# A Mamba layer between two FP4 feed-forward layers: h tiles, head and tail rearranged, and softplus's rounding term made by ScalarE and GpSimd

**Trace summary.** The page is one execution under the profiler, slowest core; times in us unless marked ns, Lnnn a source line. Parts: engine busy times, 40 slices in busy tenths (PEclk is TensorE's granted clock), DMA queues, the critical chain, the costliest instruction groups (busy, mean ns, idle before and its releaser), DMA issues. The chain is left out here.

```text
span 772.1 us, 9673 instructions
## 1 busy us (share of the span) xinstructions
PE 585.5 (76%) x3095; PEld 450.7 (58%) x3095; DVE 677.3 (88%) x1013; ACT 522.6 (68%) x1167; POOL 534.7 (69%) x382
## 2 busy tenths in 40 slices
PE   2667676878777879698878789687988788866675
PEld 1345555565555657576666567475766676646444
DVE  7536999999899989999998999899999999999742
ACT  3647868776757677767767677668677686774453
POOL 4333878687667868868686778778687887868432
PEclk9799999889988979898999979898999999988786
DMA  3006143333221513332332514233333234330000
GB/s 85 1 7 210 55 166 135 105 112 116 80 104 57 172 60 113 120 112 100 107 96 79 156 54 152 83 112 115 101 105 120 74 110 149 118 133 1 7 14 14
DMA packets 30063, 73.58 MB, mean 95 GB/s; under 512 B 3291, under 2 KB 13628, under 8 KB 30012
## 3 DMA queue, kind: packets, MB, share of 16 engines
q1 hardware_dynamic: 29024, 72.53, 28.5%
q10 hardware_dynamic: 988, 0.43, 0.2%
HBM read 70.33 MB, written 2.62 MB: 94 GB/s over the span
## 5 line engine op out<-in xcount | busy, mean ns | idle before, releaser
L378 POOL TENSOR_TENSOR hC<-hs,BC 128x1024 f32<-128x1024 f32 x128 | 346.4, 2710 | 85.4 <-DVE hs L746 85.1
L746 DVE TENSOR_TENSOR_SCAN hs<-dA_ps,dBx 128x512 f32<-128x512 f32 x192 | 229.0, 1206 | 0.7
L473 ACT ACTIVATE dA_ps<-dt,negA 128x255 f32<-128x255 f32 x384 | 166.5, 471 | 64.4 <-DVE hs L746 64.2
L726 DVE TENSOR_TENSOR dBx<-BC,dtx_ps 128x1024 f32<-128x1024 f32 x128 | 153.1, 1196 | 0.0
L912 PE MATMUL y_ps<-ident,hC 128*128 128x128 f32 x1024 | 140.2, 286 | 13.9 <-POOL hC L378 13.8
L912 PEld LDWEIGHTS y_ps<-ident,hC 128*128 128x128 f32 x1024 | 125.4, 149 | 27.5 <-POOL hC L378 17.1
L746 DVE TENSOR_TENSOR_SCAN hs<-dA_sb,dBx 128x512 f32<-128x512 f32 x64 | 79.4, 1260 | 0.0
L370 POOL TENSOR_TENSOR h_xn<-h_q,h_sc 128x704 f32<-128x704 f32 (+1 forms) x22 | 42.6, 1934 | 48.8 <-DVE h_q L651 48.8
L926 PE MATMUL f_ps<-wguT,xqT 128*128 128x352 f32 x64 | 34.2, 626 | 48.3 <-ACT xc L532 47.8
L1050 PE MATMUL f_ps<-wdT,hqT 128*128 128x128 f32 (+1 forms) x384 | 60.3, 297 | 13.7 <-ACT hqT L509 13.7
L972 PE MATMUL a_ps<-nT,inT 128*128 128x256 f32 x256 | 65.6, 414 | 0.0
(11 more groups left out here) (152 smaller groups left out, 1213.8 us busy)
## 6 DMA issues: line engine op xcount, KB each, us to landing
BC<-bc_rows SPq DMA_DIRECT2D x64, 1024.0 KB, 5.6
fx<-in_L_attn_x_dram SPq DMA_DIRECT2D x16, 128.0 KB, 2.1
out_dram<-yo SPq DMA_DIRECT2D x16, 128.0 KB, 1.9
bc_rows<-bc SPq DMA_DIRECT2D x16, 32.0 KB, 1.5
in_raw<-in_L_attn_in_proj_w_dram ACTq DMA_DIRECT2D x1, 256.0 KB
sg<-in_L_ffn_w_down_dram SPq DMA_DIRECT2D x1, 176.0 KB, 3.8
sg<-in_L_ffn_w_gate_dram SPq DMA_DIRECT2D x1, 128.0 KB, 3.5
sg<-in_L_ffn_w_up_dram SPq DMA_DIRECT2D x1, 128.0 KB, 4.0
```

The source lines that it names most:

```text
L378: nc.gpsimd.tensor_tensor(hC[b][:], hs[b][:], C.unsqueeze(2).to_broadcast([P, CN, NH, L]), ALU.mult).then_inc(S["hC_ok"], 1)
L473: last = nc.scalar.activation(dst[:, hh, 1:L], dt[p][:, hh, 1:L], ACT.Exp, scale=negA[:, hh, s:s + 1])
L726: nc.vector.tensor_tensor(dBx[c % 2][:], BC[g][:, 0, at:at + CN, :].unsqueeze(2).to_broadcast([P, CN, NH, L]), dtx_ps[:].unsqueeze(1).to_b ...
L746: nc.vector.tensor_tensor_scan(hs[s][:, j].rearrange(flat), dA.rearrange(flat), dBx[c % 2][:, j].rearrange(flat), 0.0, ALU.mult, ALU.add). ...
```

**Timings so far.**

| what | before |
|---|---|
| time, median of 3 runs | 774.78 us (772.04 to 775.85) |
| profiled execution: its time | 773.9 us |
| profiled execution: its span | 772.1 us |
| VectorE busy | 677.3 us, 88% |
| TensorE matmul busy | 585.5 us, 76% |
| GpSimd busy | 534.7 us, 69% |
| ScalarE busy | 522.6 us, 68% |
| VectorE busy in the stretch 105 to 650 us | 517.03 of 545 us |
| VectorE busy in the stretch 725 to 772 us | 17.88 of 47 us |
| same instruction (the largest magnitudes of h, L808) in two iterations in the middle | 381.94 us and 425.29 us |

**Reference program.**

```python
x = x + 0.5 * ffn(layernorm(x))      # x: 16 sequences x 256 tokens x 128
x = x + mamba(layernorm(x))
x = x + 0.5 * ffn(layernorm(x))
# ffn: q() rounds every block of 16 numbers to an FP4 grid and scales back
h = silu(q(x) @ q(w_gate).T) * (q(x) @ q(w_up).T)       # 352 wide
y = q(h) @ q(w_down).T
# mamba: 256 channels, 16 states, 4 taps
xi, z = split(x @ in_proj.T);  xc = silu(conv(xi) + b)
dt = softplus(dt_raw * dt_w + dt_b)       # dt_raw, B, C = xc @ x_proj.T
state[t] = exp(dt[t] * A) * state[t-1] + dt[t] * xc[t] * B[t]
y[t] = sum over states of state[t] * C[t], + xc * D
out = (y * silu(z)) @ out_proj.T
```

**Patch.** Four things are changed together.

1. Softplus's lost term. ScalarE writes 1 + e into SBUF (it was PSUM) and subtracts one in a further instruction; GpSimd subtracts e. VectorE's instruction is gone.
2. The h tiles of the full iterations. VectorE does the first after the dBx chunk that it preceded, and the second after the multiplication by SiLU(z) and one more scan. TensorE signals gate and up products by semaphores of their own; for the second tile the gate product waits for SiLU(z) alone, and the up product for xc.
3. The head (i = -1). The convolution comes before the z projection, the gate and up products of the second tile come earlier, in the banks of `y_ps` and `dtx_ps`, the softplus sum comes before the down projection, and dt, the first exp(dt A) and the first scan before the residual and its statistics.
4. The tail (i = 15 to 18). The last scan comes before the rounding of h, the last multiplication by C before other GpSimd work, and the gate and up products of the last tiles are made an iteration earlier, in the banks of `dA_ps`; ScalarE loads fewer function tables.

```diff
+                    if c == 0 and k.drained:
+                        hC_chunk(k, -1)
...
+                    if c == 6 and k.prep:
+                        pool.wait_ge(S["sp_kept"], preps(i))
+                        nc.gpsimd.tensor_tensor(sp_lost[:], sp_lost[:], sp_exp[:], ALU.subtract).then_inc(S["sp_lost"], 1)
...
-                    nc.scalar.activation(a_ps[:], sp_exp[:], ACT.Identity, bias=1.0).then_inc(S["sp_one"], 1)
+                    nc.scalar.activation(sp_lost[:], sp_exp[:], ACT.Identity, bias=1.0).then_inc(S["sp_one"], 1)
                     nc.scalar.activation(sp_ln[:], sp_exp[:], ACT.Ln, bias=1.0).then_inc(S["sp_ln"], 1)
+                    act.wait_ge(S["sp_one"], pr)
+                    nc.scalar.activation(sp_lost[:], sp_lost[:], ACT.Identity, bias=minus_one[:, 0:1]).then_inc(S["sp_kept"], 1)
...
+                if k.first_prep:
+                    act.wait_ge(S["dt_sum"], pr)
+                    nc.scalar.copy(dt[1 - par][:], a_ps[:]).then_inc(S["dt_ok"], 1)
+                    dA(k, NC, 0)
+                    dA(k, NC, 1)
                 if k.end:
...
                 scan_state(k, 2, 0)
+                dBx_chunk(k, 3)
                 h_tile(k, 0)
-                dBx_chunk(k, 3)
-                h_tile(k, 1)
                 if k.tail:
...
                 scan_state(k, 2, 1)
+                h_tile(k, 1)
...
                 dBx_chunk(k, 6)
-                if k.prep:
-                    dve.wait_ge(S["sp_one"], pr)
-                    nc.vector.scalar_tensor_tensor(sp_lost[:], a_ps[:], -1.0, sp_exp[:], ALU.add, ALU.subtract
-                                                   ).then_inc(S["sp_lost"], 1)
                 scan_state(k, 5, 1)
...
+                if k.last_chunks:
+                    scan_state(k, 7, 1)
                 if k.body:
                     add_big(h_xn[:, ba:bb], h_m[:, ba:bb], h_q[:, ba:bb], "h", BF)
                 if k.body:
                     take_big(h_m[:, ba:bb], h_q[:, ba:bb], "h", BF)
-                scan_state(k, 7, 1)
+                if not k.last_chunks:
+                    scan_state(k, 7, 1)
...
-                nc.tensor.matmul(g[:, 0:FI], lhsT, wguT[:, 0, :], start=True, stop=True)
-                nc.tensor.matmul(u[:, 0:FI], lhsT, wguT[:, 1, :], start=True, stop=True).then_inc(S["gu_ps"], 1)
+                if q == 1 and prep:
+                    pe.wait_ge(S["zs_ok"], prep)
+                nc.tensor.matmul(g[:, 0:FI], lhsT, wguT[:, 0, :], start=True, stop=True).then_inc(S["gate_ps"], 1)
+                if q == 1 and prep:
+                    pe.wait_ge(S["xc_ok"], prep)
+                nc.tensor.matmul(u[:, 0:FI], lhsT, wguT[:, 1, :], start=True, stop=True).then_inc(S["up_ps"], 1)
...
+                    if k.first_prep:
+                        convolution()
+                    project_z()
+                    if not k.first_prep:
+                        convolution()
...
+                    pe.wait_ge(S["scan_ok"], CHUNKS * CN)
+                    gate_up(i - 1, k.head[0], k.head[0] + 1)
+                if k.first_prep:
+                    softplus_sum()
                 if k.end:
+                    down()
```

More of the change, by code:

```diff
@@ L164, in macaron_mamba_kernel @@
         f_bn f_stats f_var f_rstd f_neg f_shift f_norm x_amax x_scd x_inv x_sc x_norm x_mag x_t x_round x_quant
-        x_trans x_evac gu_ps g_evac u_evac h_ready h_amax h_scd h_inv h_sc h_norm h_mag h_t h_round h_quant
+        x_trans x_evac gate_ps up_ps g_evac u_evac h_ready h_amax h_scd h_inv h_sc h_norm h_mag h_t h_round h_quant
         h_trans h_evac down_ps f_res
         p_bn p_stats p_var p_rstd p_neg p_shift p_norm n_trans n_evac z_ps conv_ps xc_ok zs_ok bc_ps bc_ok bc_out
-        dt_ps sp_abs sp_relu sp_exp sp_one sp_ln sp_lost dt_sum dt_ok dtx_ok
+        dt_ps sp_abs sp_relu sp_exp sp_one sp_ln sp_kept sp_lost dt_sum dt_ok dtx_ok
         BC_in0 BC_in1 BC_in2 BC_in3 dA_ok dA_early dBx_ok scan_ok hC_ok y_acc y3_ok y3_trans y3_evac o_ps x2_ok
@@ L218, in __init__ @@
                 self.start, self.head, self.body, self.end = (tiles(i - q) for q in range(4))
+                self.first_prep = i == -1
+                self.last_chunks = i == NSEQ - 1
+                self.drained = i == NSEQ
                 self.last_head = i == NSEQ + 1
@@ L280, in macaron_mamba_kernel, with banks_of @@
         gu_banks = ((g_ps[:], u_ps[:]), (f_ps[:].rearrange(flat), a_ps[:].rearrange(flat)))
+        early_banks = (gu_banks[0], (y_ps[:].rearrange(flat), dtx_ps[:].rearrange(flat)))
+        last_banks = (gu_banks[0], (dA_ps[0][:].rearrange(flat), dA_ps[1][:].rearrange(flat)))
+        def banks_of(j, q):
+            return (last_banks if j == NSEQ else early_banks if j == -3 else gu_banks)[q % 2]
         bc_rows = nc.dram_tensor("bc_rows", [NSEQ, 2, NS, L], FP32).ap()
@@ L395, in iteration @@
                         layer_norm(f_mv, f_rstd, f_shift, *k.start, "f", feeds(i))
-                    if k.has_chunk(c - 1):
+                    if k.has_chunk(c - 1) and not k.drained:
                         hC_chunk(k, c - 1)
@@ L497, in gate_up @@
             def gate_up(k, t):
-                act.wait_ge(S["gu_ps"], tiles_before(k.i - 2) + (t - k.body[0] + 1))
-                g, u = gu_banks[(t - k.body[0]) % 2]
+                act.wait_ge(S["gate_ps"], tiles_before(k.i - 2) + (t - k.body[0] + 1))
+                g, u = banks_of(k.i - 2, t - k.body[0])
                 nc.scalar.activation(sg[:, t, :], g[:, 0:FI], ACT.Silu).then_inc(S["g_evac"], 1)
                 if not k.full:
+                    act.wait_ge(S["up_ps"], tiles_before(k.i - 2) + (t - k.body[0] + 1))
                     nc.scalar.copy(up[:, t - k.body[0], :], u[:, 0:FI]).then_inc(S["u_evac"], 1)
@@ L523, in iteration @@
                 dA(k, 3, 1)
-                if k.prep:
+                if k.first_prep:
+                    for t in range(a, b):
+                        gate_up(k, t)
+                    act.wait_ge(S["conv_ps"], pr)
+                    for hh in range(NH):
+                        last = nc.scalar.activation(xc[1 - par][:, hh, :], a_ps[:, hh, :], ACT.Silu,
+                                                    bias=conv_bt[:, hh:hh + 1])
+                    last.then_inc(S["xc_ok"], 1)
+                    act.wait_ge(S["z_ps"], pr)
+                    nc.scalar.activation(zs[(n + 1) % RING][:].rearrange(flat), f_ps[:].rearrange(flat),
+                                         ACT.Silu).then_inc(S["zs_ok"], 1)
+                elif k.prep:
                     act.wait_ge(S["z_ps"], pr)
@@ L534, in iteration @@
                     last.then_inc(S["xc_ok"], 1)
-                if k.body:
+                if k.body and not k.first_prep and not k.last_body:
                     for t in range(a, b):
@@ L539, in iteration @@
                     magnitude(x_m[:, ha:hb], x_xn[:, ha:hb], "x", feeds(i - 1))
-                if k.body or k.prep:
+                if -1 <= i < NSEQ:
                     nc.scalar.preload_act_table_set(LN_EXP)
@@ L589, in iteration @@
                     nc.scalar.copy(xqT[:, ha * P:hb * P], u_ps[:, ha * P:hb * P]).then_inc(S["x_evac"], 1)
-                if k.last_body:
+                if k.last_head or k.last_body:
                     magnitude(h_m[:, a:b], h_xn[:, a:b], "h", feeds(i - 2))
+                if k.last_head:
+                    for t in range(ha, hb):
+                        gate_up(Work(i + 1), t)
+                if k.first_prep:
[3 more added lines that the diff above has]
+                    dA(k, NC, 1)
                 if k.end:
@@ L602, in iteration @@
                 dA(k, 7, 0)
-                if k.prep:
+                if k.prep and not k.first_prep:
                     act.wait_ge(S["dt_sum"], pr)
                     nc.scalar.copy(dt[1 - par][:], a_ps[:]).then_inc(S["dt_ok"], 1)
-                if k.body and not k.last_body:
+                if k.body and not k.last_head and not k.last_body:
                     magnitude(h_m[:, a:b], h_xn[:, a:b], "h", feeds(i - 2))
@@ L613, in iteration @@
                     normalize(p_n, x1[(n + 2) % RING], p_rstd, p_shift, 0, TS, "p", norms(i))
-                dA(k, NC, 0)
+                if not k.first_prep:
+                    dA(k, NC, 0)
                 dA_ahead(k, NC + 2, 0)
@@ L619, in iteration @@
                 dA_ahead(k, NC + 2, 1)
-                dA(k, NC, 1)
+                if not k.first_prep:
+                    dA(k, NC, 1)
             run(iteration, {FIRST: plain})
@@ L755, in h_tile @@
                 dve.wait_ge(S["g_evac"], tiles_before(k.i - 2) + (q + 1))
+                dve.wait_ge(S["up_ps"], tiles_before(k.i - 2) + (q + 1))
                 nc.vector.tensor_tensor(h[:, t, :], sg[:, t, :], gu_banks[q % 2][1][:, 0:FI], ALU.mult).then_inc(S["u_evac"], 1)
@@ L767, in iteration @@
                     BF = feeds(i - 2)
-                scan_state(k, 0, 0)
+                if i != 0:
+                    scan_state(k, 0, 0)
```

(66 more changed lines are left out.)

**Estimate beforehand.** VectorE, busy 517.03 of 545 us, was taken to limit the middle, its waits belonging to a ring through all engines. 774.8 - 9 (middle) - 4 (head) - 6 (tail) = 756 us, range 741 to 768.

**Outcome.** Change in run time: +0.95%.

The changed kernel took 781.43 us (median of 6 runs, 779.96 to 782.07) against 774.42 us before (6 runs). The ratio is 1.0095, with a 95% interval of 1.0075 to 1.0115: slower by about 1%.

A forecast was written before the change was run, and what follows sets the result against it.

The forecast's parts named there:

- The middle: Full iterations and six others: 0.5 to 1 us saved on each full one, 0.3 us on the others, 9 us together.
- about 1 us of GpSimd, half of it hidden: In the middle's loop through all engines: the change adds about 1 us of GpSimd work, of which half costs no time.
- a ring: Middle, through all engines: change saves some 0.8 us and 0.68 us on VectorE, adds about 0.6 us ScalarE, 1 us GpSimd.
- Most of the wait moves to the statistics.: Full iterations: most of VectorE's 1.08 and 1.32 us waits at the h tiles reappears ahead of the statistics.
- The head, 4 us forecast: Head: softplus sum, at 67.33 us behind the down projection, goes ahead, convolution first; scans start some 4 us sooner.
- The tail, 6 us forecast: Tail: last scan ahead of two 0.89 us roundings, last C multiplication earlier, gate products and table loads off final chain: 6 us.
- The way to end slower that the prediction named: GpSimd, sixteen more instructions of about 1 us, makes p_n over 1 us later per iteration: 779 us; slower given 0.04.
- 0.5 to 1 us less: Each full iteration in the middle, of 43.35 us, was to get shorter by this much.

**Why the prediction was wrong.**

The forecast was 756 us, the measured time is 781.43 us, and it is slower than before. The parts are measured by VectorE's multiplication that makes `dtx_ps`, once for each sequence. The middle, from the first of these to the last, was put at -9 us and came out at +18.2 us. Head and tail were put at -10 us and came out at -11.1 us (-1.2 before the first and -9.9 behind the last), but 3.2 us of the loss in the middle stand in its first iteration, right behind the head, and are taken up there.

**The main cause.** The new instruction on GpSimd, 1.26 us once for each sequence, ahead of the shift that the next sequence's normalization needs. With softplus's lost term put back on VectorE and all else changed, the kernel took 762.6 us in place of 781.4 us, an iteration in the middle 42.24 us in place of 44.44 us. With the new lost term alone in the kernel before, it took 791.0 us in place of 774.3 us. An idle GpSimd instruction of 1.04 us, which hands nothing on, cost 13.9 us by itself when it was put in the same place of the kernel with the lost term back on VectorE.

**The step that failed: "about 1 us of GpSimd, half of it hidden".** The prediction saw a ring (statistics on VectorE, shift on GpSimd, the normalized tile p_n on ScalarE, gate products, softplus, the residual copy `fx`, statistics), and saw GpSimd's instruction in it. It priced it by its duration. Of the 1.26 us more than half was hidden, in a gap of 0.95 us between two of GpSimd's multiplications of the states by C. But the four small instructions of 128x2 elements that make the shift had just come in ahead of VectorE's two roundings of h, 1.6 us each. Now the first of them came 0.5 us later, and the roundings 0.67 us earlier, since VectorE's own instruction for the lost term was gone from ahead of them; so they fell beside each other. Two small instructions that take 0.19 and 0.70 us took 1.58 and 2.09 us. ScalarE's wait for the shift grew from 3.12 to 5.9 us, and behind p_n stands work on exp(dt A) that VectorE then waited for: 1.63 us in one iteration, 20.5 us for all such waits. How much each of the two shifts in time costs was not tested by itself: the GpSimd instruction of 1.04 us, with VectorE's instruction in its place, made the wait 4.78 us.

**A step that was missing: the h tile between two scans.** The prediction put VectorE's new order at nothing. The waits of 1.08 and 1.32 us ahead of the h tiles did vanish. But the second tile reads PSUM, and beside it GpSimd started a multiplication of 2.35 us; the scan behind the tile, with both inputs in SBUF, took 3.18 us in place of 1.2 us, in ten iterations. With the tile moved ahead of the previous scan and all else changed the kernel took 767.1 us, 14.4 us less. With the old lost term the same edit is worth 7.7 us (762.6 to 754.9 us).

**The sum of the two.** Put right together they give 26.6 us (781.4 to 754.9 us), less than the 33.2 us of the single edits; that part of the one hides behind the other is the likely reason.

**"Most of the wait moves to the statistics."** It did not show in the changed kernel: VectorE waits 0.23 us for `fx` there in an iteration in the middle (0.31 before). It was there behind the stalled scan: with the second tile moved forward, and the scan no longer held up, VectorE waited at the statistics in all of eight full iterations, 0.29 to 1.94 us.

**The head, 4 us forecast.** The first `dtx_ps` came 1.2 us earlier. The softplus sum on TensorE starts 3.1 us earlier (64.18 in place of 67.33 us), but its three terms then ran slower, 4.7 us to the copy of dt in place of 2.8 us (64.18 to 68.91, 67.33 to 70.10). TensorE had been busy for only 0.07 of the 3.6 us before, and its granted clock was 0.60 while it made the sum; before, the down projection stood ahead of the sum, TensorE was busy throughout the 3.3 us ahead of it, and the granted clock of the sum was 1.00. The next iteration took 37.08 us in place of 33.84 us, so that the head is a loss of 2.05 us at the second `dtx_ps` (106.61 against 104.56). p_n of the next sequence comes at 76.26 us in place of 71.53, and its statistics and the down projection stand later. With the old lost term and the early tile the second `dtx_ps` is as late (106.36 us), so neither of the two costs above is behind it; that it is the head's new order was not tested by itself.

**The tail, 6 us forecast, 9.9 us measured.** From the last `dtx_ps` to the last multiplication by SiLU(z) it is 42.5 us in place of 44.6 us, and from there to the end 38.2 us in place of 46.1 us. Most of the gain is thus in the last stretch, where gate products and table loads went. The two roundings ahead of the last scan, read as 0.89 us each, took 2.14 and 0.89 us in the kernel before.

**The other side.** The way to end slower that the prediction named was this one in part: GpSimd late in the ring by over a microsecond, with 779 us. Slower was given 0.04. That 779 us lies so near the measured time is in part luck, for the stalled scan is not in it. An iteration costs 1.85 us more than before where 0.5 to 1 us less had been put.

The Trainium skill, page "SBUF — State Buffer", section "Who interferes with whom", states the exclusion that both costs rest on: two SBUF inputs on VectorE against a GpSimd instruction that reads SBUF, and the later one waits for all of the earlier. The traces agree in both directions: VectorE held for 2.0 us by GpSimd, and GpSimd's 0.19 us made 1.58 us by VectorE.

**What to carry to other kernels.**

Work moved from a full engine to one that is a third idle isn't free where that engine also has an instruction on which the other engines wait in a ring: look in the timeline for what that instruction just gets ahead of, and price being late by what it then falls beside. Taking work off the full engine moves its later instructions forward, and that can use up the same lead. Where VectorE and GpSimd both read SBUF, the order on one decides who waits on the other: in this kernel a VectorE instruction out of PSUM between two scans out of SBUF let a GpSimd instruction of 2.35 us in, and the scan behind it paid 2.0 us; with the two scans back to back GpSimd waited instead. A busy time that grows with fewer instructions can be a wait in disguise; compare the minimum and the maximum of one form. And moving a few matmuls to an earlier place, behind idle time, can cost part of what the move gains: look at the granted clock of both places.

**What the runs showed of the hardware.**

- An instruction held up by the other engine is counted as busy, not as idle: the scan showed 3.18 us, the others of its form 1.19 us at the least; in the changed kernel VectorE's share rose to 89% while it did less.
- GpSimd's smallest instructions (128x2) are held up like the large ones: 0.19 us became 1.58 us beside a rounding of 1.71 us.
- VectorE's instruction of 128x512 for the lost term takes 0.68 us with one input in PSUM (minus one and minus e in one instruction), and 0.68 us with both in SBUF (minus e alone) when nothing is beside it, but with both in SBUF 1.10 us in the median and 1.75 us at most where it stands in this kernel. On GpSimd the subtraction of e takes 1.26 us.
- Sixteen GpSimd instructions of 1.04 us, 17 us in all on an engine busy 69% of the span before the change, cost 13.9 us of the time.
- The three matmul terms of the softplus sum in the head took 2.08, 1.92 and 1.12 us at a granted clock of 0.60, after 3.6 us in which TensorE was busy for 0.07 us; in the kernel before they took 1.02 us each at a granted clock of 1.00, with TensorE busy for all of the 3.3 us ahead.
